# x3 by one matrix M = I + diag(s) P, the adapter's input from x2 W1, its bias b2 on VectorE, in a fused four-layer kernel

## The chip, the cores and the metric

One core of a Trainium2 chip runs the whole kernel as one launch. The metric is the device time of that launch in microseconds (us). The engines are TensorE (PE in the rows; its weight loads PEld), VectorE (DVE), ScalarE (ACT), GpSimd (POOL) and SyncE (SP), which issues most of the transfers.

## The reference, cut to what matters

64 images x of 128 rows and 512 columns go through four layers. Layer 0 adds a rigidly rotated and shifted copy of the image (a gather of four neighbours with weights). Layer 1 is a feed-forward layer 512 -> 2048 -> 512 with low-rank expert corrections, giving x2. Layers 2 and 3, per image, are

```
att   = tanh(x2 @ aW1 + ab1)
score = att @ av, masked by the prompt type
P     = softmax(score)                       # 128 x 128 after masking
x3    = x2 + (P @ x2) / count                # count: unmasked columns of each row
h     = relu(x3 @ W1[lang] + b1[lang])       # 512 -> 128
y     = x3 + h @ W2[lang] + b2[lang]         # 128 -> 512
out   = x3 + layernorm(y) * gamma[lang] + beta[lang]
```

The matrices W1, W2 and the vectors b1, b2, gamma, beta are picked by the image's language. In the kernel the exponentials stand in `probs` without their division; the division by the row's sum and by the count is one factor s per row (`pool_scale`), so x3 = x2 + diag(s) P x2.

## The kernel before

The images go in 32 pairs. `body(i, q)` is written out for each i, and on each engine it holds three things at once: the feed-forward layer of pair i, layers 2 and 3 (the "tail") of pair c = i - 1, and the warp (layer 0) of pair w = i + 1. Each engine runs its own list in the written order, and engines wait for each other by semaphores.

On TensorE the feed-forward layer goes in 16 splits f: `up_main(f)` and `up_low(f)` (L1535, L1542) make a split of the hidden layer, and `down(f - 6)` (L1566, L1573) multiplies an older split back. Each matrix product is made of three f16 products of high and low parts. The tail is woven in by a table, `steps`: after split f the listed tail functions run. The x1_T transposes of the next pair's warped input stand between the last `down`s. The body's first instruction on TensorE is L1551.

On VectorE a body starts with the residual (L968) of its pair. Then the order is written out by hand: `products` (L900, the products of a gathered pixel with its weights, 128x72 each), `add_column`, `weigh_rows` and `add_row` (L917, L924, L943, L946), `turn_warp` (a 32x32-wise transposition, L954), `add_warp` (L963), `hidden_low(n)` (L995, the low parts of two hidden splits), and the tail's operations between them: the row maxima (L1011), `add_pooled` (L1023), `adapted` (L1031), `centre` (L1038), `finish` (L1045). `link(...)` is an instruction with a wait for its own end; the next one starts after it. In `products(g, a, b)` g is the image and column-half of the warp (0 and 1, then 2 and 3), a and b which pixels.

On GpSimd stand the gathers (`work<-strips,gather_now`, L611, a DMA_INDIRECT; eight for one image), the Newton steps of the layer norm, and the transfer that adds beta. On ScalarE stand the hidden layer's evacuations (L1358, L1360), the weights of the warp (hats), the copies of transposed inputs (`copy_T`, L1279) and the moments of the layer norm. SyncE issues the loads; `load_lang` (L482 to L484) loads W1, W2 and the broadcast gamma row of one image.

The tail before: PE transposes x2 (`x2_T`), does the attention and the scores, transposes `probs` (`probs_T`) and multiplies with x2 (`pooled`); VectorE's `add_pooled` scales by s and adds x2, in place in x2; PE transposes x3 (`x3_T`, L1391), ScalarE copies it out (L1279); `adapter_in` is x3 W1 (L1510), `adapter_out` is h W2 (L1520) and a bf16 product that adds b2 (L1522); `adapted` adds x3.

Of the kernel before, what the change touches and what calls it, by code (L numbers as in the profile page):

```python
# [7 lines left out]
T = 128  # L8
# [55 lines left out]
def build(nc, x, fside, angle, tok_expert, tok_prompt, tok_lang, wi, wo, cwi_a, cwi_b, cwo_a, cwo_b,  # L64
# [4 lines left out]
    with ctx:  # L69
# [35 lines left out]
        N_PROD = TAPS * TAPS * D // 2  # L105
        prod_b = experts[:, cuts_now[-1]:cuts_now[-1] + 2 * N_PROD].bitcast(fp32)
# [4 lines left out]
        lb2_parts = sb("lb2_parts", [96, D], bf16)  # L111

        ident = sb("ident", [128, 128])
        prompt_mask = sb("prompt_mask", [T, 3, T])
        is_prefix = sb("is_prefix", [128, B])
# [46 lines left out]
        lang_now = sb("lang_now", [96, 2, T], bf16)  # L162
# [8 lines left out]
        beta_b = sb("beta_b", [T, 2, D])  # L171

# [21 lines left out]
        pooled_in = [tr_ps, wide_ps]  # L194
# [20 lines left out]
        lb2_zero = sem("lb2_zero")  # L215
        lb2_in = sem("lb2_in")
# [43 lines left out]
        x3T_ps = sem("x3T_ps")  # L260
# [13 lines left out]
        lang_ready = sem("lang_ready")  # L274
# [36 lines left out]
        lb2_stage = lw2[0:96, 0, :]  # L311
# [55 lines left out]
        def _(sp):  # L367
# [137 lines left out]
            sp.wait_ge(lb2_zero, 1)  # L505
            for n in range(3):
                sp.dma_start(lb2_stage[n * 32:n * 32 + NL, :], lb2).then_inc(lb2_in, 16)
# [60 lines left out]
        def _(pool):  # L568
# [4 lines left out]
            g.memset(lb2_stage, 0.0).then_inc(lb2_zero, 1)  # L573
# [87 lines left out]
        def _(dve):  # L661
# [156 lines left out]
            link(v.tensor_scalar(vneg[:, :], ident[:, :], 0.0, avc[:, 0:1], ALU.mult, ALU.subtract))  # L818


            dve.wait_ge(lb2_in, 48)
            for n in range(2):

                link(v.tensor_copy(lb2_parts[:, :], lb2_stage))
                for m in range(n + 1, 3):
                    rows = slice(32 * m, 32 * m + 32)
                    link(v.tensor_tensor(lb2_stage[rows, :], lb2_stage[rows, :], lb2_parts[rows, :], ALU.subtract))
            v.tensor_copy(lb2_parts[:, :], lb2_stage).then_inc(set_ready, 1)
# [8 lines left out]
            summed, turned, made = [0, 0], [0], [0]  # L837
# [23 lines left out]
            def body(i, q):  # L861
# [152 lines left out]
                def add_pooled(k):  # L1014

                    n = c * 2 + k
                    ps, x3 = pool_scale[:, k:k + 1], x2[:, 1 - q, k, :]
                    if k == 0:
                        dve.wait_ge(probs_ready, n + 2)
                        link(v.reciprocal(pool_scale[:, :], row_sum[:, :]))  # L1020
                        link(v.tensor_tensor(pool_scale[:, :], pool_scale[:, :], inv_count[:, bass.ds(n, 2)], ALU.mult))
                    dve.wait_ge(pooled_ps, n + 1)
                    v.scalar_tensor_tensor(x3, pooled_in[k][:, :], ps, x3, ALU.mult, ALU.add).then_inc(x3_ready, 1)  # L1023

                def adapted(k):
# [4 lines left out]
                    ge(dve, stored[k], c * 16)  # L1030
                    v.tensor_tensor(yk, wide_ps[:, :], x2[:, 1 - q, k, :], ALU.add).then_inc(adapt_read, 1)  # L1031

                def centre(b, k):
# [3 lines left out]
                    dve.wait_ge(lang_in[k], b * 48 + 48)  # L1037
                    link(v.scalar_tensor_tensor(yk, yk, neg_mean[:, k:k + 1], gamma_b[:, k, :], ALU.add, ALU.mult))  # L1038

                def finish(b):  # L1040

                    dve.wait_ge(scale_ready, b + 1)
                    for k in range(2):
# [607 lines left out]
```

## Time and profile before

| | |
|---|---|
| median of 3 runs | 2043.5 us (2041.22 to 2044.27) |
| the profiled execution | 2042.64 us, of it 2041.0 us span |
| TensorE busy | 1941.8 us (95%) |
| VectorE busy | 1833.9 us (90%) |
| ScalarE busy | 1012.4 us (50%) |
| GpSimd busy | 1022.7 us (50%) |
| bytes by DMA | 302.98 MB |

The span is the time from the first to the last instruction of the profiled execution; the 1.6 us beside it lie around it. TensorE and VectorE are both busy nearly throughout.

### The profile page before, as it was taken

Reading aid. Unit: us, or ns where it says so; the run is one execution under the profiler, and the core shown is the slowest. Engines: PE = TensorE matmul, PEld = TensorE weight load, DVE = VectorE, ACT = ScalarE, POOL = GpSimd, SP = SyncE. Lnnn points to the kernel's source line nnn. Section 1 sums busy time; section 2 is a strip of 40 time slices with the busy share of each in tenths; the row PEclk is TensorE's granted clock in tenths of the full one; section 3 lists DMA queues with packets and bytes.
Section 4 is the critical chain, followed back from the end, with each engine's and each line's share of the span. In section 5 each row is a group of like instructions: output and inputs, shape, how many; then the busy total and the mean of one; then the engine's idle time right before and its main releaser. Section 6 shows DMA issues by size and latency. Waiting matters only on the chain.

```text
span 2041.0 us, 51990 instructions
## 1 busy us (share of the span) xinstructions
PE 1941.8 (95%) x15166; PEld 1303.3 (64%) x15166; DVE 1833.9 (90%) x6410; ACT 1012.4 (50%) x2676; POOL 1022.7 (50%) x1066
## 2 busy tenths in 40 slices
PE   4559999999999999999999999999999999999996
PEld 2336667666666676666666666666676666666763
DVE  8889999999999999999999999999999999999932
ACT  2434545555555455555545555555455555554533
POOL 5314474666454564544774645654544664765101
PEclk9779999999999999999999999999999999999998
DMA  9965565665567556655665665556656655663222
GB/s 219 253 190 141 129 144 142 155 159 148 137 155 165 147 142 160 153 144 136 162 149 154 141 168 140 139 145 171 147 145 151 159 149 135 152 163 120 77 81 72
DMA packets 340309, 302.98 MB, mean 148 GB/s; under 512 B 186562, under 2 KB 264460, under 8 KB 339642
## 3 DMA queue, kind: packets, MB, share of 16 engines
q1 hardware_dynamic: 294234, 184.03, 35.6%
q0 software_dynamic: 42624, 109.35, 21.9%
q10 hardware_dynamic: 3168, 6.29, 1.0%
q8 instruction: 121, 1.98, 0.4%
q14 instruction: 162, 1.33, 0.2%
HBM read 273.71 MB, written 65.70 MB: 166 GB/s over the span
## 4 chain that ended last, share of the span: by engine, by line
PE 65%; DVE 12%; DMA 6%; issue 6%; POOL 6%; ACT 3%; DVEq 2%; SPq 0%; POOLq 0%; ACTq 0%
PE bank L1573 25%; PE bank L1535 22%; POOL work L611 5%; DMA work<-strips,gather_now 4%; PE bank L1391 3%; DVE work L900 2%; PE bank L1467 2%; PE bank L1566 2%; DVE experts L900 2%; PE bank L1510 2%; PE bank L1520 2%; PE bank L1493 2%; PE bank L1542 2%; DVEq L879 1%; PE bank L1586 1%
## 5 line engine op out<-in xcount | busy, mean ns | idle before, releaser
L611 POOL DMA_INDIRECT work<-strips,gather_now x512 | 784.0, 1531 | 155.0 <-issue 135.2
L1535 PE MATMUL bank<-x1T,wiT 128*128 128x256 f16 x6144 | 757.3, 273 | 6.2 <-ACT hidden_parts L1360 6.2
L1573 PE MATMUL bank<-woT,hidden_parts 128*128 128x512 f16 x3072 | 738.7, 380 | 0.0
L1535 PEld LDWEIGHTS bank<-x1T,wiT 128*128 128x128 f16 x6144 | 598.1, 98 | 143.2 <-issue 45.8
L1573 PEld LDWEIGHTS bank<-woT,hidden_parts 128*128 128x128 f16 x3072 | 279.7, 98 | 287.9
L1358 ACT ACTIVATE hidden<-bank 128x256 f32<-128x256 f32 x512 | 196.4, 384 | 477.9 <-PE bank L1542 444.3
L900 DVE TENSOR_TENSOR work<-work 128x72 f32<-128x72 f32 x2112 | 387.3, 284 | 43.3 <-DMA work<-strips,gather_now 31.9
L900 DVE TENSOR_TENSOR experts<-work 128x72 f32<-128x72 f32 x1984 | 359.4, 283 | 0.5
L607 POOL TENSOR_TENSOR gather_now<-group_now,no_offset 128x8 int32<-128x8 int32 x64 | 28.5, 445 | 429.9 <-DVE experts L900 372.8
L995 DVE TENSOR_TENSOR hidden_parts<-hidden,hidden_parts 128x512 f16<-128x512 f32 x256 | 175.1, 684 | 22.0 <-ACT hidden_parts L1360 21.9
L1360 ACT ACTIVATE hidden_parts<-bank 128x256 f16<-128x256 f32 x512 | 193.9, 379 | 0.0
L627 POOL TENSOR_TENSOR newton<-rstd 128x2 f32<-128x2 f32 x96 | 26.6, 277 | 295.6 <-DVE rstd L1052 290.6
L917 DVE TENSOR_TENSOR work<-work 128x768 f32<-128x768 f32 x132 | 126.3, 957 | 23.3 <-DVE y L1038 19.8
L1542 PE MATMUL bank<-low_i,experts 128*128 128x256 f16 x512 | 140.1, 274 | 4.5 <-DVE low_i L977 4.5
L917 DVE TENSOR_TENSOR experts<-experts 128x768 f32<-128x768 f32 x124 | 118.2, 953 | 1.1
L1279 ACT ACTIVATE xT<-bank 128x512 f32<-128x512 f32 x128 | 76.9, 601 | 82.6 <-PE bank L1391 82.6
L640 POOL DMA_DIRECT2D x<-in_L_cond_beta_dram x64 | 61.7, 1054 | 102.9 <-DVE y L1031 102.5
L853 DVE TENSOR_TENSOR work<-group_now,frac_pix 128x256 f32<-128x256 f32 x256 | 96.2, 417 | 0.5 <-DMA offs<-offs_dram 0.3
L1374 ACT ACTIVATE x1T<-bank 128x512 f16<-128x512 f32 x64 | 38.0, 593 | 110.9 <-PE bank L1391 110.9
L1247 ACT ACTIVATE work<-work,one 128x512 f32<-128x512 f32 x128 | 91.3, 713 | 0.0
L1244 ACT ACTIVATE work<-work 128x512 f32<-128x512 f32 x128 | 80.3, 628 | 7.1 <-DVE work L853 6.4
L1566 PEld LDWEIGHTS bank<-hidden_parts,experts 128*32 128x32 f16 x2048 | 30.8, 94 | 80.8 <-issue 72.6
(207 smaller groups left out, 2449.5 us busy)
## 6 DMA issues: line engine op xcount, KB each, us to landing
strips<-in_x_dram SPq DMA_DIRECT2D x64, 532.0 KB
lw<-in_L_cond_W_dram SPq DMA_DIRECT2D x128, 256.0 KB, 4.8
xs<-in_x_dram SPq DMA_DIRECT2D x64, 256.0 KB, 3.0
experts<-ib_dram SPq DMA_DIRECT2D x64, 256.0 KB
gamma_b<-in_L_cond_gamma_dram SPq DMA_DIRECT2D x64, 256.0 KB, 5.5
x<-in_L_cond_beta_dram POOLq DMA_DIRECT2D x64, 256.0 KB, 5.4
out_dram<-y SPq DMA_DIRECT2D x64, 256.0 KB, 2.1
work<-strips,gather_now POOLq DMA_INDIRECT x512
```

The lines of the kernel that those rows point to most:

```text
L611: g.indirect_dma_start(out=win[:, k, gi, :], out_offset=None, in_=first_half if isinstance(a, int) and a == 0 else flat, in_offset=bass.In ...
L853: v.tensor_tensor(tap_rows[:, ax, 0, m].rearrange("p (j g i) -> p j g i", g=NG, i=GP), fg.unsqueeze(1).unsqueeze(3).broadcast_to([128, GP ...
L900: last = v.tensor_tensor(into[:, :, :, j, :, row].rearrange("p a b g -> p g b a"), seen, wx.unsqueeze(2).broadcast_to([128, NG, TAPS, TAPS ...
L917: at_step[half] = signal(v.tensor_tensor(taps_of[:, 0], taps_of[:, 0], taps_of[:, b], ALU.add))
L995: v.tensor_tensor(hidden_parts[:, 1, f % RING:f % RING + 2, :], hidden[:, f % 4:f % 4 + 2, :], hidden_parts[:, 0, f % RING:f % RING + 2, : ...
L1244: s.activation(mid, before, ACT.Abs).then_inc(hat_mid, 1)
L1247: s.activation(mid, mid, ACT.Identity, scale=-1.0, bias=one[:, 0:1])
L1358: s.activation(hidden[:, f % 4, :], up_ps[f % 2][:, 0:2 * T], ACT.Relu, scale=1.0 / W_UP)
L1360: s.activation(hidden_parts[:, 0, f % RING, :], up_ps[f % 2][:, 0:2 * T], ACT.Relu, scale=1.0 / W_UP).then_inc(hidden_hi, 1)
L1535: t.matmul(b[:, 0:2 * T], wiT[:, ws, m, tile(f)], x1T[:, xs_, m, :], start=(m == 0 and ws + xs_ == 0), stop=False)
L1542: t.matmul(up_ps[f % 2][:, 0:2 * T], ewibT[:, tile(f)], low_i[:, :], start=False, stop=True).then_inc(up_done, 1)
L1573: last = t.matmul(down_ps[k][:, :], hidden_parts[:, hs, f % RING, k * T:(k + 1) * T], woT[:, ws, f, :], start=(first and n == 0), stop=False)
```

## The change

x3 is made as M x2 with M = I + diag(s) P. VectorE's new `mix_probs` makes M in `probs` (two 128x128 instructions behind the reciprocal and the product that made `pool_scale` before); `probs_T` then transposes M, and the product `pooled` is x3 itself. ScalarE copies it into x2 (`copy_x3`), in place of VectorE's `add_pooled`.

The adapter no longer needs x3 transposed: x3 W1 = M (x2 W1). `adapter_first` multiplies the already transposed x2 with W1, ScalarE copies the 128x128 result (`copy_x2_lw1`), and `adapter_in` is one 128x128 product with M transposed. `x3_T` and its two copies on ScalarE are gone.

b2 is no longer a product on TensorE. SyncE loads the broadcast b2 row of each image (a fourth transfer of `load_lang`, into what was ScalarE's scratch), VectorE's new `add_bias` makes y = x3 + b2, and `adapted` adds the product to it. The setup of b2's parts ahead of the loop is gone (VectorE L824 to L828, one GpSimd memset, three transfers).

`centre` no longer waits for its own end; `finish` does. One hat of ScalarE moves from split 10 to split 9.

```diff
@@ load_lang
+                sp.dma_start(b2_b[:, k, :], lb2[pick, :].broadcast_to([T, D])).then_inc(lang_in[k], 16)
...
@@ VectorE
-                def add_pooled(k):
+                def mix_probs():
+                    n = c * 2
+                    dve.wait_ge(probs_ready, n + 2)
+                    link(v.reciprocal(pool_scale[:, :], row_sum[:, :]))
+                    link(v.tensor_tensor(pool_scale[:, :], pool_scale[:, :], inv_count[:, bass.ds(n, 2)], ALU.mult))
+                    for k in range(2):
+                        v.scalar_tensor_tensor(probs[:, k, :], probs[:, k, :], pool_scale[:, k:k + 1], ident[:, :],
+                                               ALU.mult, ALU.add).then_inc(mix_ready, 1)
+
+                def add_bias(k):
...
-                    v.scalar_tensor_tensor(x3, pooled_in[k][:, :], ps, x3, ALU.mult, ALU.add).then_inc(x3_ready, 1)
+                    dve.wait_ge(x3_ready, n + 1)
+                    dve.wait_ge(lang_in[k], c * 64 + 64)
+                    ge(dve, stored[k], c * 16)
+                    v.tensor_tensor(y[:, k, :], x2[:, 1 - q, k, :], b2_b[:, k, :], ALU.add).then_inc(bias_added, 1)
...
-                    v.tensor_tensor(yk, wide_ps[:, :], x2[:, 1 - q, k, :], ALU.add).then_inc(adapt_read, 1)
+                    dve.wait_ge(bias_added, n + 1)
+                    v.tensor_tensor(yk, x3_ps[k][:, :], yk, ALU.add).then_inc(adapt_read, 1)
...
-                    link(v.scalar_tensor_tensor(yk, yk, neg_mean[:, k:k + 1], gamma_b[:, k, :], ALU.add, ALU.mult))
+                    centred[k] = signal(v.scalar_tensor_tensor(yk, yk, neg_mean[:, k:k + 1], gamma_b[:, k, :], ALU.add, ALU.mult))
...
+                if tail:
+                    mix_probs()
                 hidden_low(3)
...
                     add_warp(0)
-                if tail:
-                    add_pooled(0)
-                if warp:
                     products(2, 20, 28)
                 if tail:
-                    add_pooled(1)
+                    add_bias(0)
                 if warp:
                     products(2, 28, HALF)
                     add_column(2, 1)
                     offsets(3, 3)
-                hidden_low(5)
-                if warp:
                     products(3, 0, 4)
                     add_column(2, 2)
...
                     products(3, 4, 8)
+                hidden_low(5)
+                if tail:
+                    add_bias(1)
+                if warp:
                     weigh_rows(2)
@@ ScalarE
-                    hats = {6: (i + 1, 1, 0), 10: (i + 1, 1, 1)}
+                    hats = {6: (i + 1, 1, 0), 9: (i + 1, 1, 1)}
...
-                         11: [(copy_T, 0, x3T_ps)], 12: [(copy_T, 1, x3T_ps)],
-                         13: [(adapter_relu, 0)], 14: [(adapter_relu, 1)]}
+                         10: [(copy_x3, 0), (copy_x2_lw1, 0)], 11: [(copy_x3, 1), (copy_x2_lw1, 1)],
+                         12: [(adapter_relu, 0)], 13: [(adapter_relu, 1)]}
@@ TensorE
-                         8: [(probs_T, 0)], 9: [(probs_T, 1), (pooled, 0)], 10: [(pooled, 1)], 11: [(x3_T, 0)],
-                         12: [(x3_T, 1)], 13: [(adapter_in, 0)], 14: [(adapter_in, 1), (adapter_out, 0)]}
+                         8: [(probs_T, 0)], 9: [(probs_T, 1), (pooled, 0)], 10: [(pooled, 1), (adapter_first, 0)],
+                         11: [(adapter_first, 1)], 12: [(adapter_in, 0)], 13: [(adapter_in, 1), (adapter_out, 0)],
+                         14: [(adapter_out, 1)]}
```

**VectorE, behind add_warp of the first image.** Before, in the written order (line, operation, what it writes and reads, the semaphores it waits for; L995 is `hidden_low(5)` at the end, L1020 to L1023 `add_pooled`, `work<-work` and `experts<-work` the products):

```order
L963 TENSOR_TENSOR xs<-xs,experts 128x512 [waits x_in0,dve_chain]
L1020 RECIPROCAL pool_scale<-row_sum 128x2 [waits probs_ready]
L1021 TENSOR_TENSOR pool_scale<-pool_scale,inv_count 128x2 [waits dve_chain]
L1023 SCALAR_TENSOR_TENSOR x2<-bank5,pool_scale,x2 128x512 [waits pooled_ps,dve_chain]
...
L1023 SCALAR_TENSOR_TENSOR x2<-bank7,pool_scale,x2 128x512 [waits pooled_ps]
...
L917 TENSOR_TENSOR work<-work 128x768 [waits dve_chain]
L879 TENSOR_LOAD offs
L995 TENSOR_TENSOR hidden_parts<-hidden,hidden_parts 128x512 [waits hidden_hi]
```

The same stretch of the change (line numbers are those of the changed file: L950 is `add_warp`, L1017 `add_bias`, L904 `add_column`, L982 `hidden_low`):

```order
L950 TENSOR_TENSOR xs<-xs,experts 128x512 [waits x_in0,dve_chain]
...
L1017 TENSOR_TENSOR y<-x2,beta_b 128x512 [waits stored0,lang_in0,x3_ready]
...
L904 TENSOR_TENSOR work<-work 128x768 [waits dve_chain]
L866 TENSOR_LOAD offs
...
L904 TENSOR_TENSOR work<-work 128x768 [waits dve_chain]
L866 TENSOR_LOAD offs [waits pix_in2]
...
L982 TENSOR_TENSOR hidden_parts<-hidden,hidden_parts 128x512 [waits hidden_hi]
L1017 TENSOR_TENSOR y<-x2,beta_b 128x512 [waits stored1,lang_in1,x3_ready]
```

The two instructions that read a PSUM bank are gone from here; two that read x2 and the b2 row (`beta_b`) stand in their place, and `hidden_low(5)` has moved behind the second `add_column`.

**VectorE, a little earlier, ahead of hidden_low(3).** In the change (L1005 to L1008 are `mix_probs`, `ident` the identity, L904 an `add_column` ahead of it, L911 `weigh_rows`):

```order
L904 TENSOR_TENSOR experts<-experts 128x768 [waits dve_chain]
L866 TENSOR_LOAD offs
L1005 RECIPROCAL pool_scale<-row_sum 128x2 [waits probs_ready]
L1006 TENSOR_TENSOR pool_scale<-pool_scale,inv_count 128x2 [waits dve_chain]
L1008 SCALAR_TENSOR_TENSOR probs<-probs,pool_scale,ident 128x128 [waits dve_chain]
L1008 SCALAR_TENSOR_TENSOR probs<-probs,pool_scale,ident 128x128
L982 TENSOR_TENSOR hidden_parts<-hidden,hidden_parts 128x512 [waits hidden_hi]
```

Before, the load of offsets and `hidden_low(3)` stood next to each other here; the reciprocal and the product have moved up, and the two 128x128 instructions are new.

**TensorE, from split 10 to split 14.** Before (L1493 `pooled`, L1391 `x3_T`, L1510 `adapter_in`, L1520 and L1522 `adapter_out`):

```order
L1493 MATMUL bank7<-x2,probsT 128x512 [waits adapt_read,probsT_ready]
L1535 MATMUL bank1<-x1T,wiT 128x256 [waits hidden_hi]
...
L1391 MATMUL bank5<-ident,x2 128x128 [waits xT_ready,x3_ready]
L1391 MATMUL bank5<-ident,x2 128x128 x3
...
L1510 MATMUL bank6<-xT,lw1 128x128 [waits probsT_ready,lang_in0,xT_ready]
L1510 MATMUL bank6<-xT,lw1 128x128 x3
...
L1520 MATMUL bank7<-lw2,att 128x512 [waits x3_ready,h_ready]
L1522 MATMUL bank7<-lb2_parts,lang_now 128x512 [waits lang_ready]
```

In the change (L1498 `pooled`, L1508 `adapter_first`, L1517 `adapter_in`, L1523 `adapter_out`):

```order
L1498 MATMUL bank7<-x2,probsT 128x512 [waits adapt_read,probsT_ready]
L1508 MATMUL bank6<-lw1,xT 128x128 [waits probsT_ready,lang_in0]
L1508 MATMUL bank6<-lw1,xT 128x128 x3
...
L1517 MATMUL bank6<-probsT,prompt_mask 128x128 [waits g_ready]
...
L1517 MATMUL bank6<-probsT,prompt_mask 128x128 [waits h_ready]
L1523 MATMUL bank5<-lw2,att 128x512 [waits x3_ready,h_ready]
...
L1523 MATMUL bank7<-lw2,att 128x512 [waits x3_ready,h_ready]
```

The eight transposes of a pair are gone, the product with W1 has moved three steps up, a single 128x128 product stands where it was, and the two bf16 products with b2 are gone.

## Rows read from the trace of the kernel before

**Rows 1.** The page: busy us of each engine, share of the span, instructions.

```profile
PE 1941.8 (95%) x15166; PEld 1303.3 (64%) x15166; DVE 1833.9 (90%) x6410; ACT 1012.4 (50%) x2676; POOL 1022.7 (50%) x1066
```

**Rows 2.** Timeline of TensorE (start, duration, what): first instruction of some bodies.

```profile
189.11 0.59 PE L1551 MATMUL bank<-experts,low_o 128*128 128x512 f16 x2
...
892.79 0.59 PE L1551 MATMUL bank<-experts,low_o 128*128 128x512 f16 x2
...
951.32 0.59 PE L1551 MATMUL bank<-experts,low_o 128*128 128x512 f16 x2
...
1890.63 0.59 PE L1551 MATMUL bank<-experts,low_o 128*128 128x512 f16 x2
```

**Rows 3.** Waits of VectorE: us in total, times, longest.

```profile
DVE x1T L1001 <- ACT x1T L1374: 41.9, 39, 1.9
DVE work L900 <- DMA work<-strips,gather_now: 31.9, 11, 3.1
...
DVE work L917 <- DVE y L1038: 19.8, 29, 0.7
```

**Rows 4.** Timeline of GpSimd: gathers in two bodies that follow each other.

```profile
936.11 0.96 POOL L611 DMA_INDIRECT work<-strips,gather_now  x1 [0.27 <-POOL gather_now L607]
...
971.56 6.43 POOL L611 DMA_INDIRECT work<-strips,gather_now  x1 [0.30 <-issue]
...
985.62 8.43 POOL L611 DMA_INDIRECT work<-strips,gather_now  x1 [0.31 <-issue]
```

**Rows 5.** Timeline of VectorE in the same two bodies; in brackets the idle time before.

```profile
936.46 0.95 DVE L917 TENSOR_TENSOR experts<-experts 128x768 f32<-128x768 f32 x1
...
977.03 1.11 DVE L954 STREAM_TRANSPOSE experts<-warp_sum 128x512 f32<-128x512 f32 x1
...
993.29 0.96 DVE L917 TENSOR_TENSOR experts<-experts 128x768 f32<-128x768 f32 x1
997.28 0.76 DVE L900 TENSOR_TENSOR work<-work 128x72 f32<-128x72 f32 x4 [3.03 <-DMA work<-strips,gather_now]
```

**Rows 6.** Timeline of TensorE: what the tail's products cost, start to start.

```profile
925.35 0.60 PE L1391 MATMUL bank<-ident,x 128*128 128x128 f32 x4
925.78 1.47 PE L1535 MATMUL bank<-x1T,wiT 128*128 128x256 f16 x12
...
935.92 1.05 PE L1510 MATMUL bank<-xT,lw 128*128 128x128 f32 x8
936.81 1.02 PE L1520 MATMUL bank<-lw,att 128*128 128x512 f32 x2
937.67 0.38 PE L1522 MATMUL bank<-lb_parts,lang_now 96*128 96x512 bf16 x1
937.89 1.47 PE L1535 MATMUL bank<-x1T,wiT 128*128 128x256 f16 x12
```

**Rows 7.** Groups of VectorE by form: busy us, mean ns of one | idle before.

```profile
L1023 DVE SCALAR_TENSOR_TENSOR x<-bank,pool_scale,x 128x512 f32<-128x512 f32 x64 | 47.9, 749 | 8.0 <-PE bank L1493 6.9
L963 DVE TENSOR_TENSOR xs<-xs,experts 128x512 f32<-128x512 f32 x62 | 42.7, 689 | 0.0
...
L943 DVE TENSOR_TENSOR warp_sum<-work 128x256 f32<-128x256 f32 x66 | 27.4, 416 | 0.0
...
L977 DVE SCALAR_TENSOR_TENSOR low_i<-bank,low_i 32x128 f16<-32x128 f32 x64 | 18.3, 285 | 2.0
```

**Rows 8.** Two stretches of the second body: busy of each engine, PEclk, DMA share, GB/s.

```profile
991.00:995.00 4.00, 4.00 (x39) 2.93 (x37) 3.21 (x13) 3.08 (x7) 3.71 (x3) 1.00 0.02 5
971.00:981.00 10.00, 10.00 (x76) 6.09 (x74) 9.93 (x34) 4.00 (x11) 8.83 (x4) 1.00 0.97 227
```

**Rows 9.** Language transfers: an issue, L484's landing time; TensorE's last wait for one.

```profile
971.30 0.39 SPq L482 DMA_DIRECT2D lw<-in_L_cond_W_dram  x1
...
DMA to landing us min/median/max: 3.9/5.5/7.3
...
2025.22 1.13 PE L1510 MATMUL bank<-xT,lw 128*128 128x128 f32 x8 [1.50 <-DMA gamma_b<-in_L_cond_gamma_dram]
```

More of the change, by code:

```diff
@@ L171, in build @@
         beta_b = sb("beta_b", [T, 2, D])
+        b2_b = beta_b
         NA = B + 1
@@ L193, in build @@
         wide_ps = banks[7]
-        pooled_in = [tr_ps, wide_ps]
+        x3_ps = [tr_ps, wide_ps]
         in_loaded = sem("in_loaded")
@@ L259, in build @@
         x3_ready = sem("x3_ready")
-        x3T_ps = sem("x3T_ps")
+        mix_ready = sem("mix_ready")
+        g_ps = sem("g_ps")
+        bias_added = sem("bias_added")
+        g_ready = sem("g_ready")
         h_ps = sem("h_ps")
@@ L504, in _ @@
             sp.dma_start(st_lb1, lb1).then_inc(small_in, 16)
-            sp.wait_ge(lb2_zero, 1)
-            for n in range(3):
-                sp.dma_start(lb2_stage[n * 32:n * 32 + NL, :], lb2).then_inc(lb2_in, 16)
             sp.wait_ge(consts_ready, 12)
@@ L817, in _ @@
             dve.wait_ge(small_in, 16 * SMALL)
[L818 to L828, printed above, removed]
+            v.tensor_scalar(vneg[:, :], ident[:, :], 0.0, avc[:, 0:1], ALU.mult, ALU.subtract).then_inc(set_ready, 1)
             evacuate_low(4)
@@ L1043, in finish @@
                     for k in range(2):
+                        dve.wait_ge(dve_chain, centred[k])
                         dve.wait_ge(beta_in[k], b * 16 + 16)
@@ L1455, in x2_T @@
                     pe.wait_ge(x2_ready, n + 1)
-                    ge(pe, xT_ready, c * 4 + k)
+                    if k:
+                        pe.wait_ge(xT_ready, n)
+                    else:
+                        ge(pe, adapt_read, n - 1)
                     transposes(tr_ps, lambda m: x2[:, 1 - q, k, tile(m)]).then_inc(x2T_ps, 1)
@@ L1491, in pooled, with adapter_first @@
                     else:
-                        pe.wait_ge(xT_ready, c * 4 + 2)
-                    t.matmul(pooled_in[k][:, :], probsT[:, k, :], x2[:, 1 - q, k, :], start=True, stop=True).then_inc(pooled_ps, 1)
-                def x3_T(k):
+                        pe.wait_ge(xT_ready, n + 2)
+                    t.matmul(x3_ps[k][:, :], probsT[:, k, :], x2[:, 1 - q, k, :], start=True, stop=True).then_inc(pooled_ps, 1)
+                def adapter_first(k):
                     n = c * 2 + k
-                    pe.wait_ge(x3_ready, n + 1)
-                    pe.wait_ge(xT_ready, c * 4 + (k + 2))
-                    transposes(tr_ps, lambda m: x2[:, 1 - q, k, tile(m)]).then_inc(x3T_ps, 1)
+                    pe.wait_ge(lang_in[k], c * 64 + 64)
+                    if k:
+                        pe.wait_ge(g_ready, n)
+                    else:
+                        pe.wait_ge(probsT_ready, n + 2)
+                    for m in range(KT):
+                        last = t.matmul(mid_ps[:, 0:T], xT[:, k, m, :], lw1[:, k, m, :], start=(m == 0), stop=(m == KT - 1))
+                    last.then_inc(g_ps, 1)
                 def adapter_in(k):
                     n = c * 2 + k
-                    pe.wait_ge(xT_ready, c * 4 + (k + 3))
-                    pe.wait_ge(lang_in[k], c * 48 + 48)
                     if k:
@@ L1507, in adapter_in @@
                     else:
-                        pe.wait_ge(probsT_ready, n + 2)
-                    for m in range(KT):
-                        last = t.matmul(mid_ps[:, 0:T], lw1[:, k, m, :], xT[:, k, m, :], start=(m == 0), stop=(m == KT - 1))
-                    last.then_inc(h_ps, 1)
+                        pe.wait_ge(g_ready, n + 2)
+                    t.matmul(mid_ps[:, 0:T], x2_lw1[:, k, :], probsT[:, k, :], start=True, stop=True).then_inc(h_ps, 1)
                 def adapter_out(k):
@@ L1614, in body @@
                     x1_T(0)
-                if tail:
-                    adapter_out(1)
                 if ffn:
```

53 lines of the change are left out of this document (20 added, 33 removed).

## The prediction

> **What bounds the kernel now.** I read the page first. TensorE is busy for 95% of the span and VectorE for 90% [rows 1], so either may set the length, and the question is how often VectorE decides. The timeline of TensorE answers it body by body. From the first instruction of the body at 892.79 to that of the next at 951.32 are 58.53 us [rows 2], and the timeline shows TensorE without gaps worth counting in between: its own work is the length. I call such a body clean; most have 58.52 us. From 189.11 to 1890.63 are 29 bodies in 1701.52 us [rows 2], 58.67 each, so some bodies are longer.
>
> The waits of VectorE say which: in 11 bodies it waits for the gathered pixels, 31.9 us together, 2.9 each [rows 3]. If 18 bodies take 58.52, the 11 late ones share 1701.52 - 1053.36 = 648.16, or 58.92 each. In a clean body VectorE has slack: twice it waits for x1T, 41.9 us over 39 times or 1.07 each, and once, behind `centre`, 0.68 us (19.8 us over 29 times) [rows 3]. In a late body the 2.9 us use up the slack that lay around x1T, and VectorE sets the length.
>
> The rows of GpSimd show where the late body comes from. A gather's instruction takes 0.96 us when nothing disturbs it. In the body from 951.32 the second of an image took 6.43 us and ended at 977.99, during VectorE's transposition L954 (977.03 to 978.14). The eighth took 8.43 us and ended at 994.05, as VectorE ran out of work behind L917 (993.29 + 0.96 = 994.25); its pixels came 3 us later, and VectorE waited 3.03 us [rows 4, 5]. In the second hold the transfers were not the cause at its end: from 991 to 995 the DMA engines were 2% busy. In the first they were 97% busy, from 971 to 981 [rows 8]. So I take it that a gather can be held by a run of VectorE instructions, and that crowded transfers may help to start it.
>
> **The change, part by part.**
>
> TensorE. Four transposes take 925.78 - 925.35 = 0.43 us, the b2 product 937.89 - 937.67 = 0.22, a product with W1 (four 128x128 pieces) 936.81 - 935.92 = 0.89, so one piece 0.22 [rows 6]. A pair loses eight transposes (0.86) and two b2 products (0.44), and gains two 128x128 products (0.44); the W1 products only move. Net -0.86 us: a clean body becomes 57.66. The full -0.86 is worth it only where TensorE sets the length.
>
> VectorE. Gone: two `add_pooled` of 0.749 us, -1.50. New: two `add_bias`, like L963, 0.689 each, +1.38; two 128x128 instructions of `mix_probs`. This form is not in the trace: L977 (128 elements a row, one operand in PSUM) takes 0.285, L943 (256 elements) 0.416; I take 0.29, nearest in size, and 0.42 as upper bound [rows 7]. Together +0.58 (up to +0.84). The reciprocal and its product only move, and the sum is +0.46. The wait behind `centre` goes, -0.68 [rows 3], so the path through VectorE is 0.22 us shorter (bound: 0.04 longer). In a clean body its work is 58.52 - 0.68 - 2.14 + 0.46 = 56.16 us, 1.5 under the new 57.66: TensorE still sets it.
>
> Order of the two. The first W1 product now stands ahead of split 11, which comes 0.89 us later, so `hidden_low(5)` is moved behind products and the second `add_column`; I price that at nothing, as the products cover it. Without this cover VectorE would wait up to 0.89 us a body, and the 1.5 us of slack would still hold it. `mix_probs` stands ahead of `probs_T`, which waits for it: TensorE would be late only if VectorE came to it over a split late. `add_bias(1)` now waits on the copy of x3 and the language loads. Behind it in VectorE's queue stand `weigh_rows(2)` and the second image's warp, for which x1_T waits.
>
> ScalarE, at 50% [rows 1], exchanges two 128x512 copies for two such, and gains two small ones; it is hidden.
>
> SyncE. One more 256 KB broadcast per image, 16.8 MB on 303 MB. Ahead of the strips of the next warp it lengthens the crowded stretch at 971 to 981 [rows 8]. A language transfer lands 5.5 us after issue, at most 7.3 [rows 9]. In the loop the second image's loads begin at 971.30, 20 us into the body [rows 9]; their first use, the W1 product at split 11, stands where `x3_T` stood, at 925.35 or 33 us into its body [rows 6]. The added issues and 7.3 us fit into 13. In the last tail TensorE waits 1.50 us for it [rows 9]; two more issues of about 0.6 us go ahead of it, +1.2, and the shorter chain behind (no wait between the two outputs) gives some back: +1, from 0 to +2.5.
>
> Setup: six small VectorE instructions of b2's parts are gone. At the 0.4 to 0.7 us of their nearest forms (L943, L963) [rows 7] they are some 3.5 us, so the gain lies between 0 and 3.5. I take 0, because the setup's weights go through TensorE, VectorE and loads in turn and what ends last there I can't read from VectorE's work.
>
> Sum, if the bodies stay as they are (18 clean, 11 late): 18 x 57.66 + 11 x (58.92 - 0.22) = 1683.6 for 1701.5, -17.9. The two last full bodies, -1.7; the tail, +1: -18.6. Against the profiled execution's 2042.64 (0.04% under the median of 2043.5) that is 2024.
>
> **A rule against the change.** In the late body the holds ended at L954, which reads one operand, and where VectorE stopped [rows 4, 5]. The Trainium skill, "SBUF — State Buffer" (section "SBUF: two separate sides" and its practical consequences), states that a VectorE instruction with two SBUF inputs contends with a GpSimd instruction that reads SBUF, for the whole instruction, and one with at most one SBUF input doesn't. The trace agrees only in part: at 936.11 a gather took 0.96 us, while L917, with two SBUF inputs, began at 936.46 [rows 4, 5]. By that rule alone the late mode would become the usual one, at 2079 (the last rival below); by rows like 936.11 it need not.
>
> **The rivals.**
>
> 1. All gathers pass (no late bodies). `mix_probs` opens a gap with one-operand work just where the second gather was held, and without the wait behind `centre` everything comes earlier. Then 29 x 57.66 = 1672.1, -29.4, with the ends -0.7: 2012. Against it: the two operations that read PSUM, the natural openings, are gone, and there are more transfers.
>
> 2. All bodies late with one gather held: VectorE sets every body, 29 x 58.70 = 1702.3, +0.8, ends -0.7: 2043. That is the case where TensorE's saving is real and comes to nothing. For it: 11 of 29 are late now, and VectorE's saving is 0.22 only.
>
> 3. Slower. `add_pooled` read PSUM and one SBUF operand, twice between the gathers; `add_bias` reads two SBUF operands. If the seventh gather too is held until VectorE's stop at about 42 us into the body (993.29 - 951.32), a second gather of 0.95 with 0.30 of issue comes behind it: VectorE waits 1.25 longer, 59.95 a body. In all bodies: 1738.6, +37.1, ends -0.7: 2079. Its point: with n such bodies and the rest clean, the sum passes +0.2% (2047.6) at n = 16 of 29. Against it: gathers that pass in the midst of such instructions, as at 936.11.
>
> 4. The b2 transfer or the wait for x3 holds VectorE in every body. The nearest price is one SyncE issue, 0.6 us, or one evacuation of x3, 0.75; both lie within VectorE's 1.5 us of slack in a clean body. In late ones 0.7 x 11 = 8: 2032, a variant of my forecast.
>
> **How the numbers follow.** My forecast, a mixture as now or close to it (2017 to 2035): 0.36. No late bodies (2012): 0.25. All late (2043): 0.17. Seventh gather held in many bodies (2048 to 2079): 0.22. A measurement of this kernel can tell about 0.2%, 4 us. Faster: 0.36 + 0.25 + 0.03 of the all-late case, 0.64. Same: 0.13, the rest of it less 0.01. Slower: 0.22 + 0.01 = 0.23. The range goes down to the case without late bodies with 1.5 us of ends, 2011, and up to 2056, some two thirds of the bodies with the seventh held; that leaves out 0.15 above and 0.04 below. The forecast's own range is 2017 to 2035.
>
> **What the profile after should show.** Clean bodies at 57.66 on TensorE (right if 57.5 to 57.8). No wait of VectorE behind `centre`. `add_bias` at 0.69 and the 128x128 form at about 0.29. In late bodies one gather of 6 us or more that ends at L954 or at VectorE's stop. L1510's successor, W1's product, with a wait for the language transfer in the last tail alone. The prediction is wrong if the gathers of GpSimd are all short (then 2012), if VectorE waits over 4 us a body for them (2079), or if VectorE waits for x3 or b2, which I hold for covered.

## The result, and the profile after

The changed kernel takes 2018.59 us (median of 4 runs, 2016.97 to 2018.84), the kernel before beside it 2042.36 (2040.37 to 2044.27): a ratio of 0.9882 with an interval of 0.9865 to 0.9899. The profiled execution took 2018.84 us, 2017.2 of it span, 23.8 less than before.

First the page of the changed kernel (busy us, share, instructions), then the first instructions of some bodies on TensorE.

```profile
PE 1917.2 (95%) x14974; PEld 1294.7 (64%) x14974; DVE 1845.7 (92%) x6468; ACT 1011.1 (50%) x2708; POOL 935.3 (46%) x1065
```

```profile
190.42 0.59 PE L1553 MATMUL bank<-experts,low_o 128*128 128x512 f16 x2
...
1862.57 0.59 PE L1553 MATMUL bank<-experts,low_o 128*128 128x512 f16 x2
...
1920.22 0.59 PE L1553 MATMUL bank<-experts,low_o 128*128 128x512 f16 x2
...
1977.00 0.59 PE L1553 MATMUL bank<-experts,low_o 128*128 128x512 f16 x2
```

Before, the same first instruction of the last tail (layers 2 and 3 of the last pair, with little else beside them) stood at

```profile
2006.81 0.59 PE L1551 MATMUL bank<-experts,low_o 128*128 128x512 f16 x2
```

With [rows 2] the 23.8 us can be booked by place:

| place | before | after | change |
|---|---|---|---|
| start of the loop | 189.11 | 190.42 | +1.3 |
| 29 bodies | 1701.52 | 1672.15 | -29.4 |
| the two bodies behind them | 116.18 | 114.43 | -1.75 |
| last tail, to the span's end | 34.19 | 40.20 | +6.0 |

The 29 bodies are now 57.65 each (1862.57 to 1920.22, the next, is also 57.65); only the first is 0.26 longer, as it was before (58.79 for 58.52). Without a late one they would have taken 29 x 58.52 + 0.27 = 1697.35 before: 25.2 of the 29.4 us are TensorE's shorter work, 4.2 the late bodies, which are gone. VectorE's waits show that too; its longest were

```profile
DVE neg_max L997 <- PE bank L1480: 34.2, 33, 4.1
DVE hidden_parts L982 <- ACT hidden_parts L1362: 24.6, 8, 5.6
DVE x1T L988 <- ACT x1T L1376: 20.0, 33, 1.7
```

and in the whole list no line for gathered pixels stands, where [rows 3] had 31.9 us. The wait behind `centre` is gone as well, but VectorE now waits at L997 for the scores (34.2 us in 33 times, before 11.1 in 5): what it gained at 5 us into the body it gives back at 13.

The place where the late bodies began, 20 us into the body from 940.15, in the rows of GpSimd and of VectorE:

```profile
958.45 1.62 POOL L608 DMA_INDIRECT work<-strips,gather_now  x1 [0.28 <-POOL gather_now L604]
960.38 1.09 POOL L608 DMA_INDIRECT work<-strips,gather_now  x1 [0.30 <-issue]
```

```profile
959.66 0.95 DVE L904 TENSOR_TENSOR experts<-experts 128x768 f32<-128x768 f32 x1
960.53 0.15 DVE L1005 RECIPROCAL pool_scale<-row_sum 128x2 f32<-128x2 f32 x1
960.72 0.16 DVE L1006 TENSOR_TENSOR pool_scale<-pool_scale,inv_count 128x2 f32<-128x2 f32 x1
960.91 0.61 DVE L1008 SCALAR_TENSOR_TENSOR probs<-probs,pool_scale,ident 128x128 f32<-128x128 f32 x2
961.44 0.69 DVE L982 TENSOR_TENSOR hidden_parts<-hidden,hidden_parts 128x512 f16<-128x512 f32 x1
```

The second gather, 6.43 us in [rows 4], takes 1.09 here. `mix_probs` stands where `hidden_low(3)` (L982) began before. Not all gathers are short, though. The fourth is held in each of the 29 bodies, until VectorE's transposition (L941):

```profile
963.26 4.41 POOL L608 DMA_INDIRECT work<-strips,gather_now  x1 [0.31 <-issue]
```

```profile
966.76 1.11 DVE L941 STREAM_TRANSPOSE experts<-warp_sum 128x512 f32<-128x512 f32 x1
```

Before, the fourth was held for 3.56 us in the 18 bodies whose second gather passed, and none of these was late. In the 11 late bodies the hold of the second made the eighth ask 34.3 to 34.7 us into the body, where it was held for 8.4; in the other 18 it asked at 30.9 to 31.8 and passed. In the changed kernel's 29 bodies no eighth gather is held.

The two new forms cost, by VectorE's groups (mean ns behind the bar and the comma):

```profile
L1017 DVE TENSOR_TENSOR y<-x,beta_b 128x512 f32<-128x512 f32 x64 | 43.7, 682 | 13.3 <-issue 7.6 <-ACT x L1307 5.7
...
L1008 DVE SCALAR_TENSOR_TENSOR probs<-probs,pool_scale,ident 128x128 f32<-128x128 f32 x64 | 19.7, 349 | 1.1
```

The last tail, 6.0 us longer, on TensorE, and its windows (busy time of PE, PEld, DVE, ACT and POOL, each with its count; PEclk, the granted clock; DMA share; GB/s):

```profile
1987.38 0.48 PE L1489 MATMUL bank<-ident,probs 128*128 128x128 f32 x1 [2.44 <-DVE probs L1008]
...
1988.56 3.63 PE L1498 MATMUL bank<-x,probsT 128*128 128x512 f32 x4
1995.19 2.08 PE L1508 MATMUL bank<-lw,xT 128*128 128x128 f32 x8 [3.00 <-DMA gamma_b<-in_L_cond_gamma_dram]
1997.92 2.08 PE L1508 MATMUL bank<-lw,xT 128*128 128x128 f32 x8 [0.66 <-DMA gamma_b<-in_L_cond_gamma_dram]
```

```profile
1977.00:1986.00 9.00, 4.85 (x31) 3.44 (x29) 4.33 (x14) 2.96 (x9) 2.32 (x12) 1.00 0.01 5
1986.00:1992.00 6.00, 4.16 (x6) 1.48 (x6) 0.95 (x6) 1.65 (x5) 0.00 (x0) 0.55 0.69 228
1992.00:2006.00 14.00, 9.35 (x25) 5.67 (x24) 2.21 (x4) 2.83 (x9) 0.51 (x1) 0.50 0.27 87
```

The last language transfer is waited for until 1997.92, 20.9 us into the tail; before it was 2025.22 - 2006.81 = 18.4 [rows 9]: 2.5 later. The last of these transfers is issued only 0.2 us later in the tail than before (14.7 for 14.5); it lands 6.2 us behind its issue, where it took 3.9:

```profile
2021.28 0.33 SPq L484 DMA_DIRECT2D gamma_b<-in_L_cond_gamma_dram  x1
```

```profile
1991.68 0.38 SPq L485 DMA_DIRECT2D gamma_b<-in_L_cond_gamma_dram  x1
```

From the second W1 product to the end it was 15.8 before (2041.0 - 2025.22) and is 19.3 now: 3.5 more. Two things are in this. The chain behind W1 has one copy and one product more, and at full clock, in e5 and e6 below, it takes 16.9: 1.1 of the 3.5. The other 2.4 are the clock. The same eight passes with W1 took 1.13 us in [rows 9] and take 2.08 here: the granted clock is 0.50, the level of 1.2 GHz, to the end of TensorE's work. It fell around the 2.44 us in which TensorE waits for `mix_probs` (it waited 1.22 there before), ahead of the wait of 3.00 us. Before the change it had also fallen there, and was back when that product came:

```profile
2016.00:2022.00 6.00, 4.76 (x14) 2.26 (x14) 1.83 (x4) 1.50 (x5) 0.00 (x0) 0.72 0.67 216
2022.00:2030.00 8.00, 4.65 (x22) 2.65 (x22) 1.04 (x2) 3.07 (x8) 0.88 (x1) 1.00 0.25 88
```

The Trainium skill, "TensorE: Matmul & The Clock Gate" (Part 1), says that an idle TensorE is given half its clock. These rows agree in the level: 0.50, and 2.08 us for what took 1.13. TensorE was not wholly idle, though, when the clock fell: it had products to do between waits of at most 2.44 us (before the change, 1.22).

### The profile page after: what moved, and what is told of

It reads as the page before. It is cut to its first block, busy times and chain, and to the rows that moved or that the text cites. A ratio compares the mean times of both kernels' runs of the same rounds, so it can differ in the third digit from the quotient of the medians.

```text
span 2017.2 us, 51822 instructions
## 1 busy us (share of the span) xinstructions
PE 1917.2 (95%) x14974; PEld 1294.7 (64%) x14974; DVE 1845.7 (92%) x6468; ACT 1011.1 (50%) x2708; POOL 935.3 (46%) x1065
## 4 chain that ended last, share of the span: by engine, by line
PE 85%; DVE 6%; ACT 4%; issue 3%; DMA 1%; DVEq 1%; SPq 1%; POOL 0%; ACTq 0%; POOLq 0%
PE bank L1575 33%; PE bank L1537 29%; PE bank L1508 3%; PE bank L1472 3%; PE bank L1568 3%; PE bank L1393 3%; PE bank L1523 3%; PE bank L1498 3%; PE bank L1544 2%; DVE work L887 1%; PE bank L1588 1%; ACT experts L1298 1%; PE bank L1517 1%; PE bank L1480 1%; PE bank L1553 1%
## 5 line engine op out<-in xcount | busy, mean ns | idle before, releaser
L608 POOL DMA_INDIRECT work<-strips,gather_now x512 | 689.7, 1347 | 155.2 <-issue 136.4
L604 POOL TENSOR_TENSOR gather_now<-group_now,no_offset 128x8 int32<-128x8 int32 x64 | 35.3, 552 | 540.7 <-DVE experts L887 481.8
L982 DVE TENSOR_TENSOR hidden_parts<-hidden,hidden_parts 128x512 f16<-128x512 f32 x256 | 174.9, 683 | 24.8 <-ACT hidden_parts L1362 24.6
L904 DVE TENSOR_TENSOR work<-work 128x768 f32<-128x768 f32 x132 | 126.0, 954 | 3.1 <-DVE work L904 0.6
L904 DVE TENSOR_TENSOR experts<-experts 128x768 f32<-128x768 f32 x124 | 118.1, 953 | 1.1
L1240 ACT ACTIVATE work<-work 128x512 f32<-128x512 f32 x128 | 80.0, 625 | 9.3 <-DVE work L840 8.6
L1508 PEld LDWEIGHTS bank<-lw,xT 128*128 128x128 f32 x512 | 68.7, 196 | 24.8 <-issue 14.8
L1241 ACT ACTIVATE work<-work 128x512 f32<-128x512 f32 x128 | 79.3, 620 | 0.0
```

The lines of the kernel that those rows point to most:

```text
L608: g.indirect_dma_start(out=win[:, k, gi, :], out_offset=None, in_=first_half if isinstance(a, int) and a == 0 else flat, in_offset=bass.In ...
L904: at_step[half] = signal(v.tensor_tensor(taps_of[:, 0], taps_of[:, 0], taps_of[:, b], ALU.add))
L982: v.tensor_tensor(hidden_parts[:, 1, f % RING:f % RING + 2, :], hidden[:, f % 4:f % 4 + 2, :], hidden_parts[:, 0, f % RING:f % RING + 2, : ...
L1508: last = t.matmul(mid_ps[:, 0:T], xT[:, k, m, :], lw1[:, k, m, :], start=(m == 0), stop=(m == KT - 1))
```

## The experiments

Theory "opening": the second gather asks for its way at the moment at which `hidden_low(3)` starts without a pause behind `add_column`, 20.4 us into the body, and who comes first is a matter of less than 0.1 us; an instruction of `mix_probs` in that place lets the gather through. Its rival: late bodies went because VectorE is earlier (`centre`). For the size: TensorE's saving is what bodies gain, or VectorE's is.

**e1: the kernel before, with the reciprocal and the product moved up.**

```diff
+                def scale_probs():
+                    n = c * 2
+                    dve.wait_ge(probs_ready, n + 2)
+                    link(v.reciprocal(pool_scale[:, :], row_sum[:, :]))
+                    link(v.tensor_tensor(pool_scale[:, :], pool_scale[:, :], inv_count[:, bass.ds(n, 2)], ALU.mult))
...
                     offsets(3, 0)
+                if tail:
+                    scale_probs()
                 hidden_low(3)
```

> The kernel before, with one thing of the change: the reciprocal and the product that make s stand ahead of hidden_low(3) instead of ahead of add_pooled(0). Theory 'opening' (the second gather of an image asks at the same moment, 20.4 us into the body, at which hidden_low(3) starts without a pause behind add_column, and is held when it loses; the reciprocal, with its small operand and the pause behind it, lets it through): no body in which the second gather takes over 6 us, no wait of VectorE for gathered pixels (31.9 us in the kernel before), all bodies at 58.52, some 4 us faster in all (-0.2%). Rival 'earlier VectorE' (the late bodies went because centre no longer waits): about a third of the bodies stay late, time as before.

Measured: ratio to the kernel before 0.9986 (0.9976 to 0.9996), span 2036.7. Every body behind the first (58.79) is 58.52, and no wait for gathered pixels is left; the second gather of the body from 949.45:

```profile
969.68 1.10 POOL L611 DMA_INDIRECT work<-strips,gather_now  x1 [0.30 <-issue]
```

So 0.3 us of VectorE work in this place take the late bodies away, and that alone is worth 0.14%.

**e2: the kernel before, with centre not waiting.**

```diff
-                    link(v.scalar_tensor_tensor(yk, yk, neg_mean[:, k:k + 1], gamma_b[:, k, :], ALU.add, ALU.mult))
+                    centred[k] = signal(v.scalar_tensor_tensor(yk, yk, neg_mean[:, k:k + 1], gamma_b[:, k, :], ALU.add, ALU.mult))
...
+                        dve.wait_ge(dve_chain, centred[k])
                         dve.wait_ge(beta_in[k], b * 16 + 16)
```

> The kernel before, with only centre's wait for its own end taken to finish. Theory 'opening': the second gather still meets hidden_low(3), late bodies stay (5 to 15 of 29, DVE waiting 15 to 45 us in all for gathered pixels), since VectorE waits for the scores at 13 to 18 us into the body and gives back there what it gained. Rival 'earlier VectorE': no late bodies, no wait for gathered pixels.

Measured: 2042.28 us in its one run (the kernel before 2042.76), and by VectorE's waits

```profile
DVE work L900 <- DMA work<-strips,gather_now: 30.9, 10, 3.5
DVE neg_max L1010 <- PE bank L1476: 30.5, 33, 4.1
```

The late bodies stay, and the gain at `centre` is given back at the scores. The rival falls.

**e3: the changed kernel, with mix_probs one place later.**

```diff
-                if tail:
-                    mix_probs()
                 hidden_low(3)
+                if tail:
+                    mix_probs()
```

> The changed kernel, with mix_probs one place later, behind hidden_low(3) instead of ahead of it. Theory 'opening': hidden_low(3) again starts without a pause behind add_column at 20.4 us, so the second gather is held again in some bodies, but only until the reciprocal that now follows 0.6 us later: its duration has two values, 1.1 us and about 1.5 to 2.2 us, and no body gets late; time within 0.2% of the changed kernel, if probs_T, which waits for mix, is not made late (mix ends at about 22.0, probs_T stands at 22.1). Rival 'earlier VectorE': all second gathers at 1.1 us.

Measured: 2028.69 us in one run, and the second gather has the two durations: 1.1 us in 24 of 29 bodies, 1.70 in 5, as in this one:

```profile
791.29 1.71 POOL L608 DMA_INDIRECT work<-strips,gather_now  x1 [0.30 <-issue]
```

That is the race come back, and cut short by the reciprocal. But the time was 10 us above the changed kernel's, where I had expected none: in three bodies (59.23 to 59.84 us) the eighth gather was held for 9.3 us, 5.5 us of the bodies' time together; 3.9 lie ahead of the loop (below, e11). The moments at which later gathers ask are as fine as that of the second.

**e4: TensorE's saving given back.** Each product of `adapter_in` is done three times.

```diff
+                    for n in range(2):
+                        t.matmul(mid_ps[:, 0:T], x2_lw1[:, k, :], probsT[:, k, :], start=True, stop=True)
                     t.matmul(mid_ps[:, 0:T], x2_lw1[:, k, :], probsT[:, k, :], start=True, stop=True).then_inc(h_ps, 1)
```

> The changed kernel, with each single product of adapter_in done three times, so four more 128x128 fp32 products a pair, 4 x 0.22 = 0.88 us, what the change took off TensorE. If TensorE alone sets the length: every body 58.53, 28 us slower than the changed kernel (+1.4%). Rival (VectorE or the vanished late bodies carry the gain): less than 10 us slower.

Measured: 2051.66 us, ratio to the kernel before 1.0035 (1.0022 to 1.0048). Nearly all bodies are 58.54:

```profile
955.99 0.59 PE L1555 MATMUL bank<-experts,low_o 128*128 128x512 f16 x2
...
1014.54 0.59 PE L1555 MATMUL bank<-experts,low_o 128*128 128x512 f16 x2
```

Against the profiled execution of the changed kernel the span is 33.1 us longer: 26.5 in the 29 bodies, 1.8 in the next two, 1.2 in the tail, 3.6 ahead of the loop (below, e11). TensorE alone sets a clean body, and its saving, given back, leaves a kernel slower than before.

**e5: the language loads earlier.**

```diff
+            def load_weights(c, k):
...
+                ge(sp, adapt_ps, c * 2)
+                ge(sp, bias_added, c * 2)
                 sp.dma_start(lw1[:, k, :, :], lW1[pick].squeeze(0).rearrange("(t p) a -> p t a", p=128)).then_inc(lang_in[k], 16)
...
                         load_mask(i - 1, k)
+                for k in range(2):
+                    if there(i, 1):
+                        load_weights(i - 1, k)
...
-                        load_lang(i - 1, k)
+                        load_gamma(i - 1, k)
```

> The changed kernel, with W1, W2 and b2 of a pair loaded ahead of the stores of the pair before (they are free once its adapter is done), and gamma alone, with a semaphore of its own, where all four stood. Theory 'late landing, then slow clock' for the last tail (40.2 us against 34.2 before the change: the language transfers land 2.5 us later, and behind the 3 us of idle TensorE runs at a granted clock of half, which costs the other 3.5): no wait of TensorE for gamma_b or b2, granted clock 1.0 to the end, last tail 31 to 33 us, time 7 to 9 us below the changed kernel (about 2010, ratio to the kernel before 0.984). Rival 'the tail's own chain got longer' (x2 W1, copy, product, relu, product): tail still 38 to 40 us, time as the changed kernel.

Measured: 2011.35 us (2011.12 to 2012.65), ratio 0.9842 (0.9829 to 0.9856): the best of all versions, 7 us below the changed kernel. The bodies stay at 57.65. The loop starts at 189.41, 1.0 earlier; the last tail goes from 1975.98 to 2009.7, 33.7 us, 6.5 less. No wait for a language transfer is left, and the clock falls and comes back, ahead of the second W1 product:

```profile
1985.00:1992.00 7.00, 5.18 (x13) 2.85 (x14) 1.63 (x5) 1.64 (x5) 0.00 (x0) 0.52 0.40 143
1992.00:2000.00 8.00, 4.21 (x20) 2.35 (x18) 2.83 (x4) 4.23 (x12) 1.77 (x2) 1.00 0.05 4
```

```profile
1992.84 1.13 PE L1519 MATMUL bank<-lw,xT 128*128 128x128 f32 x8 [0.46 <-ACT prompt_mask L1322]
```

I had expected 31 to 33 us and a clock of 1.0 throughout. The tail's sparse stretch halves the clock for a while in the kernel before, the changed one, e5 and e6; it stayed there only in the changed kernel, where 3.00 us of waiting came behind. The rival holds in part: from that product to the end it is 2009.7 - 1992.84 = 16.9 us at full clock, 1.1 more than the kernel before took.

**e6: the b2 rows not loaded** (the line of `load_lang` left out, the counts 48 for 64). The output of this kernel lacks b2.

> The changed kernel, with the b2 rows never loaded (add_bias adds what lies in that buffer; the output lacks b2). Theory as for e5: the language transfers of the last tail land 2 to 3 us earlier, TensorE's idle time there is under 1 us, the clock stays at 1.0, the last tail is 34 to 36 us, the time 4 to 6 us below the changed kernel, and the 29 bodies stay at 57.65 (the 16.8 MB cost nothing in the loop). Rival 'the transfers crowd the loop': bodies or holds change. Rival 'landing only': tail 37.5 us.

Measured: 2012.56 us, ratio 0.9852 (0.9835 to 0.9868). All bodies behind the first are 57.65, as with the 16.8 MB; the tail is 34.65 us, and TensorE's waits for the language in it are two of 0.49. From the second W1 product to the end it is 16.9 us, as in e5. So the b2 rows cost nothing in the loop and 5.5 us in the last tail.

**e7: hidden_low(5) back in its old place.**

```diff
                     offsets(3, 3)
+                hidden_low(5)
+                if warp:
                     products(3, 0, 4)
...
-                hidden_low(5)
                 if tail:
                     add_bias(1)
```

> The changed kernel, with hidden_low(5) put back behind the first add_column(2, 1), where it stood before the change (add_bias(1) stays). VectorE comes there 31.5 us into the body, the second hidden part of split 11 is ready at 33.0: it waits 1 to 2 us a body for ScalarE. By my price (the wait fits into VectorE's 2.2 us of idle time a body) the bodies stay at 57.65 and the time within 0.2% of the changed kernel. Rival: the moved instruction carries the gain, bodies longer by 0.3 us or more, 10 us and more slower.

Measured: 2018.04 us (2016.59 to 2021.93), the changed kernel's time. VectorE waits 18 us more for ScalarE's hidden parts,

```profile
DVE hidden_parts L982 <- ACT hidden_parts L1363: 42.9, 38, 5.6
```

0.61 each time, less than the 1 to 2 I had expected, and behind the first all but two bodies stay at 57.65 (one 58.52, one 57.89). The moved order is not where the gain is.

**e8: each add_bias twice.**

```diff
+                    link(v.tensor_tensor(y[:, k, :], x2[:, 1 - q, k, :], b2_b[:, k, :], ALU.add))
                     v.tensor_tensor(y[:, k, :], x2[:, 1 - q, k, :], b2_b[:, k, :], ALU.add).then_inc(bias_added, 1)
```

> The changed kernel, with each add_bias done twice, the first with a wait for its own end: 2 x (0.62 + 0.68) = 2.6 us more a pair on VectorE, against 2.2 us of idle time in a body. If VectorE's slack is what its idle time says: bodies 57.9 to 58.2, 7 to 16 us slower than the changed kernel. Rival 'VectorE was the bound already': 2.6 us a body, 75 us slower. Rival 'the slack is bigger' (its waits are for others): no change.

Measured: 2021.26 us, 2.7 above the changed kernel. The wait for the own end is short here, the second instruction starts 0.71 us behind the first:

```profile
974.97 0.68 DVE L1017 TENSOR_TENSOR y<-x,beta_b 128x512 f32<-128x512 f32 x1
975.68 0.69 DVE L1018 TENSOR_TENSOR y<-x,beta_b 128x512 f32<-128x512 f32 x1
```

So the ballast was 1.4 us a body, not 2.6 (a wait costs 0.68 in `centre`'s place, about 0.1 here), and VectorE's idle time took it nearly whole: bodies of 57.74 on average, VectorE idle about 1.1 us where it was 2.2.

**e9 and e10: which instruction opens the way.** The kernel before, with one short instruction ahead of `hidden_low(3)` and no wait for its end; in e9 the reciprocal, in e10 a product of two operands.

```diff
+                if tail:
+                    dve.wait_ge(probs_ready, c * 2 + 2)
+                    early[0] = signal(v.reciprocal(pool_scale[:, :], row_sum[:, :]))
                 hidden_low(3)
```

```diff
...
+                    early[0] = signal(v.tensor_tensor(pool_scale[:, :], row_sum[:, :], inv_count[:, bass.ds(c * 2, 2)], ALU.mult))
                 hidden_low(3)
```

> The kernel before, with the reciprocal alone (0.15 us, one SBUF operand) ahead of hidden_low(3), with no wait for its end there (add_pooled(0) waits for it). It tells what opened the way in e1: if an instruction with one SBUF operand is enough, all second gathers at 1.1 us, no late bodies, bodies of 58.52. If it was the pause of the waits for their own ends: late bodies stay, 5 to 15 of 29.

> The kernel before, with a product of two small SBUF operands (128x2, 0.16 us, into pool_scale, which the reciprocal writes again later) ahead of hidden_low(3), without a wait for its end. It is e9 with two operands in place of one. If the operands decide, as the rule on two SBUF inputs has it: late bodies stay, 5 to 15 of 29, second gathers of over 6 us. If any short instruction between the long ones opens the way: none, as e9.

Measured, one run each: e9 2041.49 us, e10 2038.72. No second gather is held in either, with two operands no more than with one (e10, the body from 950.59):

```profile
970.83 1.18 POOL L611 DMA_INDIRECT work<-strips,gather_now  x1 [0.31 <-issue]
```

```profile
970.19 0.95 DVE L917 TENSOR_TENSOR experts<-experts 128x768 f32<-128x768 f32 x1
971.06 0.16 DVE L1146 TENSOR_TENSOR pool_scale<-row_sum,inv_count 128x2 f32<-128x2 f32 x1
971.13 0.69 DVE L995 TENSOR_TENSOR hidden_parts<-hidden,hidden_parts 128x512 f16<-128x512 f32 x1
```

`hidden_low(3)` (L995) starts 0.07 us later by it. In e9 the third gather is held instead, in all bodies, for 5.05 us,

```profile
974.23 5.05 POOL L611 DMA_INDIRECT work<-strips,gather_now  x1 [0.30 <-issue]
```

which a body bears; in two bodies the eighth is held for 9.0, one of them late (59.18). In e10 the third is held for 5.04 us in 6 of the 29 bodies; all behind the first are 58.52. So neither the number of operands of the short instruction nor a pause decides. Whether it is the 0.07 us or the short instruction itself that lets the second gather pass, these runs do not separate. The kernel before speaks for the 0.07 us: in 25 of its bodies the second gather asks 0.13 to 0.17 us ahead of `hidden_low(3)`, and is held in 11; in three it asks 0.22 to 0.30 ahead, and passes, as in e9 and e10, where it is at least 0.21 in every body. At the leads of 0.14 to 0.16 at which it is held it also passes in other bodies, so what decides there stays open.

**e11: e5, with an opening in the first body,** which has no tail and so no `mix_probs`.

```diff
                 if tail:
                     mix_probs()
+                else:
+                    link(v.memset(neg_max[:, 0:1], 0.0))
                 hidden_low(3)
```

> e5 with one small memset and a wait for its end ahead of hidden_low(3) in the bodies that have no tail (the first one, whose mix_probs is missing, and the warm-up). In e3, e4 and e8 VectorE waited about 3 us for gathered pixels in that first body, and the loop began at 194.1 to 194.3 us instead of 189 to 190.4. Theory 'opening': that body's second gather passes at 1.1 us, the loop begins at 188 to 191 in every run, time as e5's without such a hold, 2010 to 2012. Rival: it is held as before in a part of the runs, and the loop begins at 194.

Measured: 2014.42 us (2011.86 to 2019.24). The loop began at 195.48, and VectorE waited 2.99 us for pixels ahead of it: the rival holds. It is the eighth gather that is held there, not the second, in this run as in e3's:

```profile
168.78 8.69 POOL L619 DMA_INDIRECT work<-strips,gather_now  x1 [0.30 <-issue]
```

In e5 the eighth asked 0.46 us earlier, at 168.32, and took 1.03. So the opening stood in the wrong place for it. The loop's start varies for this reason over the traces of the changed kernel and its variants: 194 to 195.5 us where this gather is held (e3, e4, e8, e11), 189 to 190.4 where it passes.

## Why the prediction was right, and where it was wrong

**Right: what TensorE saves.** The step said -0.86 a pair and clean bodies of 57.66; they are 57.65, and e4 gives the saving back to the same size.

**Right: what VectorE pays, and its slack.** `add_bias` takes 0.682 for 0.689; the 128x128 form 0.349, between the 0.29 I took and the bound of 0.42. The slack was priced at 1.5 us a body and is 2.2; e8 fills 1.4 of it almost for nothing. That `hidden_low(5)` costs nothing in its new place holds, and e7 shows that the old place would have cost nothing either.

**Wrong: the late bodies.** My forecast kept 11 late bodies of 58.70; none is left. It was my first rival (0.25), with the cause that I named for it, `mix_probs` in the place where the second gather was held; e1 shows that this cause alone is enough. The likelier case was chosen because two natural openings were removed further on, and no measurement said that those mattered: the eighth gather, which comes behind the first `add_bias`, passes in every body. Nor did all gathers have to pass, as the rival and the sign ("the gathers of GpSimd are all short") had it: the fourth is held for 4.4 us in every body, and a body bears that. The step that failed is the sum 18 x 57.66 + 11 x 58.70; 29 bodies at 57.65 are some 11 us less. One reading was rough besides: the eighth gather's hold ended 0.2 us ahead of the end of L917 (994.05 for 994.25), not where VectorE stopped.

**Wrong: the last tail.** I took +1, from 0 to +2.5, and it is +6.0. Three terms were wrong. The wait: I took 1.2 later for two more issues; it is 2.5, of which the later issue is 0.2 and the longer way to landing the rest. The chain behind it: I had it shorter, as no wait stands between the two outputs; at full clock it is 1.1 longer (16.9 in e5 and e6 for 15.8 before), since W1's product now has a copy and a product more behind it. The clock: that TensorE would go on at half of it, 2.4, was no term of the sum at all. e5 and e6 take the wait and the clock away; the longer chain stays.

**Half right: the setup.** The 3.5 us of b2's parts bought nothing: VectorE waits 4.52 us for a load of offsets at 63 us, where it waited 0.27 before. The loop starts 1.3 us later; e5 and e6, with the same setup of b2, start it at 189.4 and 189.0, so these 1.3 are within what single traces differ by.

**Not borne out: the rule against the change.** By the rule of the Trainium skill, "SBUF — State Buffer" ("SBUF: two separate sides"), on two SBUF inputs alone, `add_bias` in place of `add_pooled` should have held more gathers. The changed kernel's loop has no late body, and e10's instruction with two operands lets the gather pass. The holds of 3.6 to 9.3 us that do occur stand in runs of long instructions with two SBUF operands, and those of the second and fourth gather end at the transposition, which reads one, as the rule has it. But the rule's "for the whole instruction" is short of these holds: they outlast many instructions, none of which takes much over 1 us. How often the second is held changed with one instruction of 0.16 us.

The two misses have opposite signs: 2012.5, the time of the right rival, and the 5 us of the tail and 1.3 of the setup that it lacks, are the 2018.8 of the profiled execution. That the forecast of 2024 lay near is in part luck: 11 us too much in the bodies, 6 too little at the ends.

## What to carry to other kernels

When a stretch has two lengths in one trace, ask first at which instant the two part, and which two engines meet there; a fraction of a microsecond of work in that place, moved for another reason, can remove the longer one or bring it. A term at the kernel's end must be worked out with the chain behind the wait and the clock that it leaves to TensorE, not only with the wait. And loads that gate the end should be issued when their buffers come free, not where the loop has them: e5 gains 7 us, 6.5 of them in the tail by this.

## What was not expected of the hardware

Whether the second gather's instruction on GpSimd is held changed with one short VectorE instruction, by which the next starts 0.07 us later (11 of 29 bodies before, none in e10); a hold lasts up to 9.3 us. In the thin last tail the granted clock falls to about half (0.72, 0.55 and 0.52 over stretches of 6 to 7 us). Before the change, with a wait of 1.50 us, and in e5, with none, it came back for TensorE's last products; in the changed kernel, with a wait of 3.00 us, it did not. A wait for the own end costs 0.68 us behind `centre` and about 0.1 behind `add_bias`.
